# A 16-batch attention between two expert layers: the next batch's statistics and normalisation at other places of the turn, and two groups of the value product in one run

## The edit

The four statistics steps of the next batch go from places 0.30 to 0.43 to places 0.04 to 0.14, and the four normalisation steps from 0.595 to 0.715 to 0.175 to 0.475. In the list of a quad's steps PV B goes from behind the quad's own group C scores to just ahead of PV C, which stands behind the next quad's group A scores. The shares by which the list is spread over the turn follow: A 4, B 0, C 8, where each had 4.

```diff
-NEXT_INPUT = [(0.30, ("STATS", 0)), (0.34, ("STATS", 1)), (0.38, ("STATS", 2)), (0.43, ("STATS", 3)),
-              (0.595, ("NORM", 0)), (0.635, ("NORM", 1)), (0.665, ("NORM", 2)), (0.715, ("NORM", 3))]
+NEXT_INPUT = [(0.04, ("STATS", 0)), (0.075, ("STATS", 1)), (0.105, ("STATS", 2)), (0.14, ("STATS", 3)),
+              (0.175, ("NORM", 0)), (0.235, ("NORM", 1)), (0.425, ("NORM", 2)), (0.475, ("NORM", 3))]
@@ quads_probs
     for g in range(first, last):
         steps += banks_of("S2", g, "A")
         if g > first:
-            steps += [("PV", g - 1, "C")]
+            steps += [("PV", g - 1, "B"), ("PV", g - 1, "C")]
         steps += banks_of("S2", g, "B") + [("PV", g, "A")]
         if g > first:
             steps += [("OUT", g - 1)]
-        steps += banks_of("S2", g, "C") + [("PV", g, "B")]
-    return steps + [("PV", last - 1, "C")]
+        steps += banks_of("S2", g, "C")
+    return steps + [("PV", last - 1, "B"), ("PV", last - 1, "C")]
@@
-SHARE = {"S1": 6, "S2": 6, "PV": 4, "OUT": 2, "NEG": 0, "MAX": 1}
+SHARE = {"S1": 6, "S2": 6, "OUT": 2, "NEG": 0, "MAX": 1}
+PV_SHARE = {"A": 4, "B": 0, "C": 8}
+def share(step):
+    return PV_SHARE[step[2]] if step[0] == "PV" else SHARE[step[0]]
@@ place
-    total, done, spread = sum(SHARE[step[0]] for step in main), 0, []
+    total, done, spread = sum(share(step) for step in main), 0, []
     for step in main:
         spread.append((done / total, step))
-        done += SHARE[step[0]]
+        done += share(step)
```

## The computation

```python
x = x + 0.5 * ffn(layernorm(x))      # routed experts (64, top 6) and a shared one
x = x + attn(layernorm(x))
x = x + 0.5 * ffn(layernorm(x))      # x is (16, 512, 256) float32

def attn(x, wq, w_down, wk_up, wv_up, wo):       # H = 16 heads of D = 16
    q, lat = (x @ wq).reshape(B, T, H, D), x @ w_down
    k, v = (lat @ wk_up).reshape(B, T, H, D), (lat @ wv_up).reshape(B, T, H, D)
    q, k = rope(q), rope(k)
    scores = einsum('bqhd,bkhd->bhqk', q, k) / sqrt(D)
    scores = where(page(k) <= page(q), scores, min)          # pages of 64 tokens
    return einsum('bhqk,bkhd->bqhd', softmax(scores), v).reshape(B, T, E) @ wo
```

## The kernel as it stood

| | |
|---|---|
| time, median of 3 runs | 1884.46 us (1883.58 to 1885.12) |
| the profiled execution: its own time, its span | 1889.52 us, 1887.7 us |
| busy over the span: PE, DVE, ACT, POOL | 1781.1, 1311.3, 1077.8, 844.5 us |
| 1000 to 1100 us, in the attention: PE, DVE, ACT, POOL busy | 98.01, 72.53, 76.13, 57.03 us |
| 1100 to 1200 us: PE, DVE, ACT, POOL busy | 98.10, 74.24, 74.89, 57.59 us |
| granted TensorE clock in both stretches | 1.00 |
| S1 and S2 matmuls (L1514, L1526), 950 to 1250 us | 97.0 and 97.2 us busy |
| PV matmuls (L1542), 950 to 1250 us | x812, 68.6 us busy |
| normalisation on ACT (L65), 950 to 1250 us | x24, 14.8 us busy, 618 ns each |
| statistics on DVE (L1392), 950 to 1250 us | x24, 10.1 us busy, 420 ns each |

### Profiler output for the unedited kernel

One profiled execution on the slowest core, in us unless ns is written; L12 is line 12 of the kernel. 1 busy time (PEld: TensorE's weight loads), 2 busy tenths in 40 slices (PEclk: granted clock), 3 DMA queues, 4 the chain that ended last, 5 costly groups with the idle time before them and its releaser, 6 DMA issues. The chain is left out here.

```text
span 1887.7 us, 32027 instructions
## 1 busy us (share of the span) xinstructions
PE 1781.1 (94%) x10554; PEld 1092.8 (58%) x10554; DVE 1311.3 (69%) x3400; ACT 1077.8 (57%) x2260; POOL 844.5 (45%) x923
## 2 busy tenths in 40 slices
PE   6999999999966799999999999999899999999997
PEld 3666666777742355555555555555466666667775
DVE  4777777566648577777777777777277777766664
ACT  4666665125424677777777777777666666621111
POOL 1111111777747665555555555551011111157786
PEclk9999999999978899999999999999999999999999
DMA  2324341999943333333333333332122434259996
GB/s 89 119 86 143 96 132 54 265 256 263 259 87 100 91 102 103 102 102 102 103 102 103 102 102 103 91 91 81 46 87 73 144 96 140 65 161 261 259 267 134
DMA packets 192303, 243.71 MB, mean 129 GB/s; under 512 B 17576, under 2 KB 159624, under 8 KB 192143
## 3 DMA queue, kind: packets, MB, share of 16 engines
q1 hardware_dynamic: 166030, 202.36, 35.5%
q0 software_dynamic: 24576, 37.77, 10.7%
q10 hardware_dynamic: 1536, 1.58, 0.3%
HBM read 126.65 MB, written 63.86 MB: 101 GB/s over the span
## 5 line engine op out<-in xcount | busy, mean ns | idle before, releaser
L1423 DVE TENSOR_REDUCE a_smax<-a_p_ring 128x1 f32<-128x512 f32 (+2 forms) x768 | 355.0, 505 | 132.9 <-PE a_p_ring L1514 127.4
L1319 ACT ACTIVATE a_probs<-a_p_ring 128x512 f32<-128x512 f32 x640 | 368.2, 608 | 106.6 <-PE a_p_ring L1526 105.3
L1514 PE MATMUL a_p_ring<-p_ks,p_qs 100*128 100x512 bf16 (+3 forms) x1024 | 245.2, 305 | 17.4 <-ACT a_smaxT L1356 5.7
L1526 PE MATMUL a_p_ring<-p_qs,p_ks 103*128 103x512 bf16 (+3 forms) x1024 | 243.5, 304 | 7.3 <-ACT a_probs L1319 5.8
L54 POOL TENSOR_TENSOR f_rstd<-f_mv,eps 128x4 f32<-128x4 f32 x31 | 14.4, 463 | 506.0 <-DVE f_mv L48 503.7
L694 ACT ACTIVATE e_silu<-e_p_up 128x176 f32<-128x176 f32 x128 | 40.6, 318 | 311.7 <-PE e_p_up L786 311.7
L533 PE MATMUL f_p_up<-f_xnT,ws1T 128*128 128x512 f32 x384 | 185.5, 605 | 0.1
L574 PE MATMUL f_p_z<-ws2T,f_hidden 128*128 128x256 f32 (+1 forms) x768 | 182.1, 387 | 0.7 <-DVE f_hidden L404 0.7
L533 PE MATMUL f_p_up<-f_xnT,ws3T 128*128 128x512 f32 x384 | 180.4, 592 | 0.0
L141 POOL DMA_INDIRECT h_got<-rows,slot_token x128 | 126.1, 985 | 120.4 <-DVE slot_token L504 81.1
L1542 PE MATMUL a_p_out<-a_probs,p_v 128*32 128x512 f32 (+3 forms) x2048 | 176.6, 445 | 0.4 <-ACT a_probs L1319 0.4
(11 more groups left out here) (173 smaller groups left out, 3541.5 us busy)
## 6 DMA issues: line engine op xcount, KB each, us to landing
h_w<-w_in SPq DMA_DIRECT2D x128, 352.0 KB
p_qs<-a_parts SPq DMA_DIRECT2D x192, 128.0 KB, 2.4
p_ks<-a_parts SPq DMA_DIRECT2D x192, 128.0 KB, 2.4
h_w<-w_in SPq DMA_DIRECT2D x128, 176.0 KB
rows<-first_row SPq DMA_DIRECT2D x16, 640.0 KB, 6.4
rows<-f_row SPq DMA_DIRECT2D x16, 640.0 KB, 6.2
x<-x_in SPq DMA_DIRECT2D x16, 512.0 KB, 5.4
acc<-x SPq DMA_DIRECT2D x16, 512.0 KB, 3.3
```

The lines of the kernel that those rows point to most:

```text
L1319: nc.scalar.activation(to[:], p_score[s][:], ACT.Exp, scale=SCALE).then_inc(score_free[s], 1)
L1423: ins = nc.vector.tensor_reduce(smax[:, t, 4 * g + h:4 * g + h + 1], p_score[s][:, at:at + length], AX.X, ALU.max)
L1514: ins = nc.tensor.matmul(p_score[s][:, at:at + length], qs[1 - u][0:SR + MASK, 4 * g + h, t * P:(t + 1) * P], ks[1 - u][0:SR + MASK, 4 * g ...
L1526: ins = nc.tensor.matmul(p_score[s][:, at:at + length], ks[u][0:SR + MASK + TOP, 4 * g + h, t * P:(t + 1) * P], qs[u][0:SR + MASK + TOP, 4 ...
```

## A guess before measuring

The prediction took TensorE, busy about 98% in the attention of batches 1 to 12, to set the pace. Its terms summed as -9 - 13 + 8 = -14 us to 1870 us, range 1857 to 1884.

## Timing with the edit

The kernel now needs 0.75% more time.

The changed kernel takes 1900.85 us (median of 4 runs, 1898.52 to 1902.60) against 1884.02 us before in the same runs: a ratio over the runs of 1.0075, with a 95% interval of 1.0059 to 1.0091 (the two medians alone give 1.0089). It is slower, by 17 us between the medians, and clear of the noise by either figure. The profiled execution of it spans 1898.2 us; that of before, at 1889.52 us, was itself 5 us above its median.

A forecast was written before the change was run, and what follows sets the result against it.

The forecast's parts named there:

- First term: On TensorE, joining value-product runs B and C saves 0.21 us in three quads a turn, about 9 us.
- Second term: Moving normalisations to the turn's first half, where ScalarE idles, cuts TensorE's waits for ScalarE by 1.0 us a turn, 13 us.
- Third term: Before the first normalisation ScalarE waits about 1 us for GpSimd's scales, costing 0.6 us a turn, 8 us in all.
- The strongest way to the other side: Scales wait reaches TensorE in full (+25 us), old waits only move, joins give 9 us: 1900 us; chance of slower 0.09.

## Afterwards

### Why the prediction was wrong

The forecast was 1870 us, 14 us less; measured were 17 us more. The side was wrong.

A stall here is the time by which TensorE starts its next instruction later than it does behind the same matmuls where nothing holds it. Stalls are added up over one turn of 47 to 49 us in one profile of each kernel, and the twelve turns with the full list of steps are taken as alike.

**Main cause.** Group B's value product used to stand between the group C scores of a quad and the group A scores of the next, where it kept TensorE busy for 1.0 us without filling a PSUM bank of the ring. Twice a turn VectorE needs that time. Once it takes the maxima of the two group C banks with a shuffle between them, and once it adds an output projection to the residual, does a shuffle and takes the maximum of the first group C bank: 2.2 us each, of which the shuffle is about 0.72 and a maximum 0.68 us. With the product moved one group of scores later, TensorE comes round the ring of six banks 1.1 us sooner and stands in front of the bank that VectorE hasn't read: 0.97 and 1.08 us a turn. With the value product changed alone, statistics and normalisations at their old places, the kernel took 1902.38 us against 1885.45, as much as the whole change loses; with the same joined run left behind its own quad's scores it took 1886.49 us against 1885.61, and both stalls were gone; with the shuffle 0.5 us shorter, in the kernel with the value product changed alone, each stall was 0.5 us shorter. So it is the place of the run that costs, and not the join.

**First term: the join saves 0.21 us in three quads, about 9 us, and "lies on TensorE's own path, so it should show in full".** The size was right: a turn without its stalls takes 44.62 us where it took 45.30, so 0.68 us are saved, about the same in every kernel that has the join. The scores of a bank are followed after 0.31 us by a value product and after 0.22 us by other scores or by a float32 matmul on the whole array, and each join makes one such step fewer, 0.09 of its 0.22 us. The Trainium skill, "TensorEngine Tiling (Array Packing)", Key Properties, says that a change of the tiling mode drains TensorE. The trace agrees: the value products are the only ones in four 32-column strips, and the longer distance stands ahead of them. What failed is "in full". The diff did two things to run B, it joined it and it moved it, and the prediction priced the first alone. This is the step that turned the sign: 0.68 us saved, 2.1 us of new stalls. And even with the joined run behind its own quad 0.40 us a turn came back as stalls, most of it because group C's product then stood 0.57 us for its exponentials; that kernel was no faster than the kernel before (ratio 1.0001).

**Second term: early normalisations take 13 us of waiting for ScalarE away.** By themselves they took nothing: with the statistics and normalisations moved and the value product as it was, the second half of the turn kept 1.77 us of stalls against 1.74. The prediction read 3.0 us a turn of weight loads waiting for ScalarE and put half of it down to the normalisations that ScalarE did there. But ScalarE takes its work in order, its casts in that half wait for GpSimd's rotation, and with the normalisations gone it idled 0.70 us for GpSimd ahead of a cast whose next neighbour, a copy, TensorE waits for. Part of the 3.0 us was hidden besides: counted by the starts of matmuls, all stalls of a turn before came to 1.85 us. Only with the run joined and moved are the early normalisations worth 0.64 us a turn, and why wasn't tested.

**Third term: ScalarE waits for the scales, +8 us.** The mechanism was as forecast, and its size for TensorE too: ScalarE stood 2.23 us once a turn where "about 1 us" was forecast, of which the ring hides most. It costs 0.61 us a turn with the statistics and normalisations moved alone (forecast 0.6), 7 us in 12 turns, of the 9 us by which that kernel is slower. With the run joined and moved it costs 1.63 us at its place (1.21 + 0.26 + 0.16), since the pause that would have covered it has gone too; but it takes the place of a 0.97 us stall for VectorE, so that it adds 0.66 us. The whole change with the first two normalisations at 0.235 and 0.24 had 0.68 us a turn less, 1892.16 us in all, and VectorE's stall of 0.96 us was back.

**The sum.** A turn of the whole change: 0.68 us less work, 2.54 us more stalls in the first half, 0.63 us fewer in the second, 1.23 us in all; times 12 turns 14.8 us of the 16.8 measured. Where the other 2 us lie isn't known. The parts of the change don't add up: 0.89% for the joined run and 0.50% for the places, together 0.75%.

The strongest way to the other side was written down as 1900 us, nearly the time measured, but for another reason: it had the wait for the scales reach TensorE in full and the joined run give its 9 us. That the numbers agree is luck.

### What to carry to other kernels

Work of the bottleneck engine that fills no shared buffer is also a pause for the engines that empty the buffers. Before such work is moved, read from the trace what the others do during it: here 1 us of group B's product covered the end of a VectorE queue of 2.2 us, and moving it cost three times what the join saved. And a wait for an in-order engine says only who came last; take away the work seen there, and it may wait for a third engine at the same instruction, as ScalarE did for GpSimd.

### What the runs showed of the hardware

With the first two normalisations and also the third and fourth pair swaps put later than in the changed kernel, TensorE stood idle for 2.12 us, and behind that its granted clock was down. Stretches of that kernel (us from the start; length; busy us and instructions of PE, PEld, DVE, ACT, POOL; granted clock, DMA share, GB/s); the idle time lies from 951.65 to 953.77 us, around the start of the middle one:

```profile
945.00:953.00 8.00, 6.65 (x64) 3.25 (x56) 7.46 (x19) 5.14 (x11) 7.32 (x9) 1.00 0.82 233
953.00:963.00 10.00, 9.23 (x62) 4.03 (x63) 4.49 (x10) 6.39 (x13) 4.95 (x6) 0.66 0.09 30
963.00:970.00 7.00, 7.00 (x61) 4.71 (x59) 5.67 (x13) 5.19 (x12) 1.20 (x5) 1.00 0.54 144
```

In the middle one a score matmul of 512 columns took 0.63 us where it took 0.38, and the run of 24 value matmuls 2.79 us where it took 1.50, until the lower of the two clocks, 1.2 GHz, gave way to 2.4 GHz again at about 960 us. The idle times of 1.05 us and less in the changed kernel left the clock at 1.00. Short idle times are no guarantee, though: in one turn of the kernel with the joined run behind its own quad, TensorE stood 0.54 and 0.40 us within two microseconds (798.6 to 800.6 us), and from 802 to 804 us its granted clock was 0.50. A value product of 8 matmuls took 1.93 us there where it takes 1.07. The turns around it, with idle times of 0.26 and 0.40 us at the same places, stayed at 1.00.
